# A fused adaLN, Mamba and tree-FFN block: prologue rearranged, residual rows added by TensorE

### What is the reference?

```python
h = _layernorm(x) * (1 + ca) + sa
xp, z = jnp.split(h @ W_in, 2, axis=-1)
u = jax.nn.silu(_causal_depthwise_conv(xp, conv_w, conv_b))
dt_r, Bm, Cm = jnp.split(u @ W_xp, [DT_RANK, DT_RANK + D_STATE], axis=-1)
delta = jax.nn.softplus(dt_r @ W_dt + dt_bias)
# step of the scan: h = exp(delta * A) * h + delta * B * u;  y_t = sum_n h * C
y = _selective_scan(u, delta, -jnp.exp(A_log), Bm, Cm, D_skip)
x = x + ga * ((y * jax.nn.silu(z)) @ W_out)
h = _layernorm(x) * (1 + cb) + sb
gate = jax.nn.sigmoid((h @ Wq.T) @ routers.T)
# leaf_prob: the product of gate or 1 - gate along each of 256 paths
x = x + gb * ((leaf_prob @ leaf_values) @ Wout_w.T + Wout_b)
```

### What does the change do?

The path matrices are made in the prologue, in three pieces, instead of in group 0. The scaling of the tail weights is split: the output weights at step 20 of group 0, the leaf weights at step 10 of group 1. The statistics of groups 2 and 3 are taken in the prologue, between the casts of b, and their reciprocal deviations together. The silu of z runs one group later. Six idle matmuls ahead of the first u products are removed, and part of the gate arithmetic moves behind a copy. For the output product and the leaf product of groups 0 to 6 (leaf: 0 to 5), TensorE starts the PSUM bank with the residual rows through an identity matmul, and ScalarE copies the finished sum over the rows, where VectorE added product and rows.

```diff
-    T_GATE, T_ADD, T_STATS, T_RSTD, T_OFF, T_XHAT = (4, 5), 12, 12, 19, 20, 24
-    U_FIN = 24
+    T_GATE, T_STATS, T_RSTD, T_OFF, T_XHAT = (4, 5), 12, 19, 20, 24
+    NORMS = {2: (4, 3)}
+    NORMS.update({g: (g + 1, g) for g in range(4, GROUPS)})
...
-    W_TURN, W_COPY, W_MUL, W_TAKE, W_SCALE = (3, 7), (5, 9), 10, 12, 20
+    W_TURN, W_COPY, W_MUL, W_TAKE, W_SCALE = (3, 7), (5, 9), 10, 12, (20, 10)
...
-            def make_paths():
-
-                chain(nc.gpsimd.memset(path[:, :, :], 0.0))
-                chain(nc.gpsimd.memset(path[0:1, 1, :], 1.0))
-                for level in range(1, DEPTH):
+            def t_offset(g):
+
+                pool.wait_ge(s_trs, g + 1)
+                nc.gpsimd.tensor_tensor(t_nm[:, :], t_mv[:, :, 0], t_nm[:, :], ALU.mult).then_inc(s_tnm, 1)
+
+            def f_offset(first, end, ready):
+
+                pool.wait_ge(s_frs, ready)
+                nc.gpsimd.tensor_tensor(f_nm[:, first:end, :], f_mv[:, first:end, :, 0], f_nm[:, first:end, :],
+                                        ALU.mult).then_inc(s_fnm, 1)
+
+            def make_paths(first, end):
+
+                for level in range(first, end):
                     nodes = 1 << (level - 1)
                     below = P // nodes // 2
                     for side in range(2):
                         leaves = path[:, side, :].rearrange("p (q i) -> p q i", q=nodes)
                         leaves = leaves[:, :, side * below:(side + 1) * below]
                         picked = nc.gpsimd.affine_select(out=leaves, in_=leaves, compare_op=ALU.not_equal, fill=1.0,
                                                          base=nodes, pattern=[[1, nodes], [0, below]],
                                                          channel_multiplier=-1)
                         if level == DEPTH - 1 and side:
                             picked.then_inc(s_path, 1)
                         else:
                             chain(picked)
 
-            def scale_tail_weights():
-
-                pool.wait_ge(s_wtake, 1)
+            chain(nc.gpsimd.memset(path[:, :, :], 0.0))
+            chain(nc.gpsimd.memset(path[0:1, 1, :], 1.0))
+            make_paths(1, 3)
+            pool.wait_ge(s_fxh, 1)
+            make_paths(3, 5)
+            pool.wait_ge(s_wconv, TAPS)
+
+            chain(nc.gpsimd.memset(neg_ident[:, :], 0.0))
+            nc.gpsimd.affine_select(out=neg_ident[:, :], in_=neg_ident[:, :], compare_op=ALU.not_equal, fill=-1.0,
+                                    base=0, pattern=[[-1, P]], channel_multiplier=1).then_inc(s_negid, 1)
+            chain(nc.gpsimd.memset(sel[:, :, :], 0.0))
+            for first in (B_HI, B_MID, B_LO):
+                for part in range(2):
+                    some = sel[:, part * N // 2:(part + 1) * N // 2, :]
+                    picked = nc.gpsimd.affine_select(out=some, in_=some, compare_op=ALU.not_equal, fill=1.0,
+                                                     base=-first - part * N // 2, pattern=[[-1, N // 2], [0, P]],
+                                                     channel_multiplier=1)
+                    if first == B_LO and part:
+                        picked.then_inc(s_sel, 1)
+                    else:
+                        chain(picked)
+            make_paths(5, DEPTH)
+
+            def scale_output_weights():
+
                 pool.wait_ge(s_gates, 1)
                 pool.wait_ge(s_w, 16 * n_rest)
-                chain(nc.gpsimd.tensor_tensor(leaf_out[:, 1, :], leaf_out[:, 1, :], wo_b[:, :], ALU.add))
-                chain(nc.gpsimd.tensor_tensor(leaf_out[:, 0, :], leaf_out[:, 0, :], wo_b[:, :], ALU.add))
                 for b in range(BATCH):
                     for i in range(2):
-                        nc.gpsimd.tensor_tensor(w_out_g[:, b, i, :], w_out[:, i, :], gate_raw[:, b, 0, :], ALU.mult)
+                        last = nc.gpsimd.tensor_tensor(w_out_g[:, b, i, :], w_out[:, i, :], gate_raw[:, b, 0, :],
+                                                       ALU.mult)
+                last.then_inc(s_wready, 1)
+
+            def scale_leaf_weights():
+
+                pool.wait_ge(s_wtake, 1)
+                for i in range(2):
+                    chain(nc.gpsimd.tensor_tensor(leaf_out[:, i, :], leaf_out[:, i, :], wo_b[:, :], ALU.add))
+                for b in range(BATCH):
+                    for i in range(2):
                         last = nc.gpsimd.tensor_tensor(leaf_out_g[:, b, i, :], leaf_out[:, i, :], gate_raw[:, b, 1, :],
                                                        ALU.mult)
-                last.then_inc(s_wready, 1)
+                last.then_inc(s_lready, 1)
...
-                    if g == 0 and s == W_SCALE:
-                        scale_tail_weights()
-                        make_paths()
-                    if 2 <= m2 < GROUPS and s == N_OFF:
-                        offset(m2, f_mv, s_frs, f_nm, s_fnm)
+                    if g == 0 and s == W_SCALE[0]:
+                        scale_output_weights()
+                    if g == 1 and s == W_SCALE[1]:
+                        scale_leaf_weights()
+                    if m2 in NORMS and s == N_OFF:
+                        f_offset(m2, *NORMS[m2])
                     if 0 <= t < GROUPS and s == T_OFF:
-                        offset(t, t_mv, s_trs, t_nm, s_tnm)
+                        t_offset(t)
...
+            def rstd(var, rs, nm, ready, count, done):
+                act.wait_ge(ready, count)
+                chain(nc.scalar.activation(rs, var, ACT.Ln, bias=eps_col[:, :]))
+                chain(nc.scalar.activation(rs, rs, ACT.Exp, scale=-0.5))
+                nc.scalar.activation(nm, rs, ACT.Copy, scale=-1.0).then_inc(done, 1)
...
-                    if norm and s == N_RSTD:
-                        rstd(m2, f_mv, f_rs, f_nm, s_fvar, s_frs)
+                    if m2 in NORMS and s == N_RSTD:
+                        end = NORMS[m2][0]
+                        rstd(f_mv[:, m2:end, :, 1], f_rs[:, m2:end, :], f_nm[:, m2:end, :], s_fvar, end, s_frs)
                     if norm and s == N_XHAT:
                         if m2 > 2:
                             wait_job(act, "f", "tr", 0, m2 - 1)
-                        normalise(m2, f_rs, f_nm, s_fnm, m2 - 1, f_xhat, s_fxh)
+                        normalise(m2, f_rs[:, m2, :], f_nm[:, m2, :], s_fnm, max(1, m2 - 2), f_xhat, s_fxh)
...
-                    if front and s == F_SILU:
-
-                        wait_read(act, "f", "xp", 1, f)
-                        u_part = zu[:, f % 2, HALVES:, :]
-                        nc.scalar.activation(u_part, u_part, ACT.Silu).then_inc(s_silu, 1)
-                        for fz in (0, 1) if f == 1 else (f,):
-                            wait_read(act, "f", "z", 1, fz)
-                            z_part = zu[:, fz % 2, 0:HALVES, :]
-                            nc.scalar.activation(z_part, z_part, ACT.Silu).then_inc(s_zsilu, 1)
+                                                 ACT.Copy).then_inc(s_read["f"], 1)
+                    if g >= 0 and s == F_SILU:
+                        if front:
+
+                            wait_read(act, "f", "xp", 1, f)
+                            u_part = zu[:, f % 2, HALVES:, :]
+                            nc.scalar.activation(u_part, u_part, ACT.Silu).then_inc(s_silu, 1)
+
+                        wait_read(act, "f", "z", 1, g)
+                        z_part = zu[:, g % 2, 0:HALVES, :]
+                        nc.scalar.activation(z_part, z_part, ACT.Silu).then_inc(s_zsilu, 1)
                         nc.scalar.preload_act_table_set("natural_log_exp_and_others")
...
+                    for name, g2, here in (("out", t, tail), ("ff", u, leaf)):
+                        if here and s == read_step("t", name, 0):
+                            wait_job(act, "t", name, 0, g2)
+                            nc.scalar.activation(xs[:, g2 * TILES:(g2 + 1) * TILES, :],
+                                                 job("t", name, 0, g2)[1][:, :].rearrange("p (i d) -> p i d", d=DM),
+                                                 ACT.Copy).then_inc(s_read["t"], 1)
...
                 gate_products()
-                keep_warm_on(dA[2], 6)
                 pe.wait_ge(s_h0, 1)
                 u_product(0)
...
+            def add_rows(bank, g):
+
+                nc.tensor.matmul(bank[:, :], ident[:, :],
+                                 xs[:, g * TILES:(g + 1) * TILES, :].rearrange("p i d -> p (i d)"),
+                                 start=True, stop=False, skip_group_check=True)
...
+                        add_rows(bank, g)
                     for i in tiles:
                         for hh in range(HALVES):
                             last = nc.tensor.matmul(bank[:, i * P:(i + 1) * P], ygT[:, hh, i * P:(i + 1) * P],
-                                                    w_out_g[:, b, hh, :], start=hh == 0, stop=hh == HALVES - 1)
```

(98 more changed lines are left out.)

### What did one profiled run look like?

How to read it: one execution, slowest core, us unless ns; L and a number is a source line. 1 busy time by engine, 2 the same in 40 slices (tenths; PEclk the granted TensorE clock), 3 DMA queues, 4 the chain that set the end, 5 groups by cost and what they waited for, 6 DMA issues and landing times. The chain is left out here.

```text
span 510.9 us, 6652 instructions
## 1 busy us (share of the span) xinstructions
PE 407.7 (80%) x2111; PEld 283.5 (55%) x2143; DVE 460.8 (90%) x550; ACT 368.4 (72%) x673; POOL 427.0 (84%) x238
## 2 busy tenths in 40 slices
PE   8979652797679967997979787996789786666787
PEld 5437331575556745584647555673547554554554
DVE  5889694899999999999999999998899989999961
ACT  2378972378876998588967998698766896448654
POOL 2549788999999889998899899989799889989700
PEclk9999885799779988898989988999889997796999
DMA  7484033220262008300453008300722027300001
GB/s 176 135 276 163 1 105 147 103 83 1 89 268 83 1 6 308 125 23 1 147 208 104 1 25 330 104 2 0 261 95 103 1 65 291 103 2 1 21 1 41
DMA packets 23714, 51.06 MB, mean 100 GB/s; under 512 B 4473, under 2 KB 13824, under 8 KB 19584
## 3 DMA queue, kind: packets, MB, share of 16 engines
q1 hardware_dynamic: 23680, 50.64, 28.9%
HBM read 48.01 MB, written 2.62 MB: 99 GB/s over the span
## 5 line engine op out<-in xcount | busy, mean ns | idle before, releaser
L568 POOL TENSOR_TENSOR hc<-h,c_rows 128x1024 f32<-128x1024 f32 x126 | 296.0, 2363 | 30.8 <-DVE h L1291 24.0
L1291 DVE TENSOR_TENSOR_SCAN h<-dA,state,dbu 128x512 f32<-128x512 f32 x192 | 233.4, 1264 | 3.8 <-ACT dA L656 3.8
L656 ACT ACTIVATE dA<-delta,a_neg 128x512 f32<-128x512 f32 x256 | 173.9, 686 | 55.7 <-DVE h L1291 54.9
L1070 PE MATMUL yb<-ident,hc 128*128 128x128 f32 x1024 | 162.4, 295 | 26.6 <-POOL hc L568 24.2
L1070 PEld LDWEIGHTS yb<-ident,hc 128*128 128x128 f32 x1024 | 136.9, 154 | 77.4 <-issue 49.3
L1304 DVE TENSOR_TENSOR dbu<-du,bb 128x1024 f32<-128x1024 f32 x88 | 105.5, 1199 | 7.6 <-PE bb L1095 2.6
L555 POOL TENSOR_TENSOR dbu<-du,b_rows 128x1024 f32<-128x1024 f32 x40 | 94.5, 2363 | 4.3 <-DMA b_rows<-bc_dram 4.3
L1291 DVE TENSOR_TENSOR_SCAN h<-dA,dbu 128x512 f32<-128x512 f32 x64 | 74.1, 1204 | 10.0 <-POOL dbu L555 6.6
L1095 PE MATMUL bb<-b_parts,sel 128*128 128x512 bf16 x63 | 27.3, 433 | 45.1 <-DVE dbu L1304 44.3
L976 PE MATMUL mf<-f_hT,w_conv 128*128 128x512 f32 x112 | 53.4, 601 | 1.8 <-ACT zu L715 1.2
L1095 PEld LDWEIGHTS bb<-b_parts,sel 128*128 128x128 bf16 x88 | 9.0, 102 | 63.3 <-DVE dbu L1304 34.5
(11 more groups left out here) (200 smaller groups left out, 529.1 us busy)
## 6 DMA issues: line engine op xcount, KB each, us to landing
c_rows<-bc_dram SPq DMA_DIRECT2D x32, 1024.0 KB, 7.4
b_rows<-bc_dram SPq DMA_DIRECT2D x40, 256.0 KB, 9.0
xs<-in_L_attn_x_dram SPq DMA_DIRECT2D x8, 256.0 KB, 3.8
out_dram<-xs SPq DMA_DIRECT2D x7, 256.0 KB, 5.8
ygT<-in_L_attn_conv_w_dram SPq DMA_DIRECT2D x1, 512.0 KB, 5.0
bc_dram<-xd SPq DMA_DIRECT2D x8, 64.0 KB, 1.6
probT<-in_L_wmod_dram SPq DMA_DIRECT2D x1, 384.0 KB, 3.9
w_in<-in_L_attn_W_in_dram SPq DMA_DIRECT2D x1, 256.0 KB, 4.1
```

The lines of the kernel that those rows point to most:

```text
L568: nc.gpsimd.tensor_tensor(hc[:, pair % RC, :, :], h[:, pair % RH, :, :], c_rows[:, q, n % NQ, :].unsqueeze(1).broadcast_to([P, HALVES, T]) ...
L656: nc.scalar.activation(dA[ke % RD][:, :], delta[:, ge % 2, half, :], ACT.Exp, scale=a_neg[:, half, n:n + 1]).then_inc(s_dA, 1)
L1070: last = nc.tensor.matmul(bank[:, tile], hc[:, pair % RC, half, tile], ident[:, :], start=False, stop=n == N - 1, is_transpose=True, skip_ ...
L1291: v.tensor_tensor_scan(h[:, pair % RH, half, :], dA[k % RD][:, :], dbu[:, pair % RW, half, :], start, ALU.mult, ALU.add).then_inc(s_scan, 1)
```

### What were the times without the change?

| | before |
|---|---|
| median of 3 runs | 511.05 us (510.07 to 511.46) |
| time of the profiled execution | 512.9 us, span 510.9 us |
| VectorE busy | 460.8 us (90%) |
| GpSimd busy | 427.0 us (84%) |
| TensorE matmul busy | 407.7 us (80%) |
| ScalarE busy | 368.4 us (72%) |
| mean granted clock of TensorE, share of full speed | 0.903 |
| first scan starts | 32.41 us |

### What was expected?

The prediction took VectorE, 90% busy, to set the pace, with ScalarE, GpSimd and TensorE each able to hold it up. Savings of 9 + 1 + 3.5 + 1.2 + 7 less 10.5 made 11 us: 500 us, range 490 to 506.

### Did it help?

The edit saved 2.5% of the run time.

The kernel after takes 498.81 us (median of 4 runs, 497.85 to 499.32) against 511.25 us before, timed beside it. The ratio is 0.9752, with a 95% interval of 0.9715 to 0.9788: 12.4 us, or 2.5%, less.

The account below looks back on a forecast made before the run.

Parts of the forecast that it names:

- Group 0: First group: VectorE's waits on GpSimd for dbu and du shrink, about 9 us saved; one silu fewer on ScalarE, perhaps 1 us.
- The start: Before the first scan: idle matmuls go and group 2's statistics move between b casts, limited by VectorE's chain; 3.5 us saved.
- Statistics of group 3: These statistics also leave VectorE's scan stream, saving 1.2 us.
- The leaf add: Leaf product's residual add leaves VectorE six times, with 3.2 us of waits on TensorE: 7 us saved.
- The output add: VectorE's 0.68 us add goes, but statistics wait for a ScalarE copy: 1.6 us lost in six groups, 1 in the last.
- the last group: Output product's residual add there: statistics waiting for the ScalarE copy were to cost 1 us.
- The sum of the residual part: Both residual adds leaving VectorE: minus 7 us for the leaf product, plus 10 to 11 us for the output product.
- The other side: Slower, near 518 us, if GpSimd's pieces still stalled VectorE 9 us and leaf copies 1.6 us each; chance of slower 0.04.
- 487 us: Whole kernel's time if the tail's statistics never waited for the ScalarE copy; no separate chance given.

### Why was the prediction right, and which steps missed?

The prediction said 500 us, within 490 to 506, and the kernel takes 498.81. The main cause of the gain is that GpSimd's long run left group 0. With the path matrices and all of the scaling put back there, and the rest of the change kept, the kernel took 508.70 us, 9.9 us more than with the whole change, of 12.4 us gained (by the ratios to the kernel before, 0.9928 against 0.9752, it is about 9 us), and VectorE waited 7.0 us for dbu, which a scan reads, and 2.4 us for du, which dbu is made from, behind that run. Made in the prologue, the matrices cost little: with them back in group 0 the first scan started at 29.84 us, only 0.2 us earlier.

**Group 0: right.** The prediction took 6.6 us and 2.5 us of VectorE's waits on GpSimd, and about 1 us for the silu that left the group's ScalarE block: 10 us. From the first scan of group 0 to that of group 1 it became 10.4 us less. The longest wait for an exponential there, at the silu block, fell from 2.81 to 1.85 us, close to the 1 us.

**The start: direction right, size off.** The prediction took 3.5 us; the first scan starts 2.4 us earlier. The statistics of group 2, about 1.2 us, came as forecast: du and dbu start 1.92 us apart before and 0.72 us after. The missed step is the worth of the 2.70 us of idle matmuls, set at some 2.2 us and limited by VectorE. The first b cast, which reads a TensorE product and leads to the first dbu, starts at 24.14 us before and at 23.01 us after, 1.1 us earlier. This is its line before:

```profile
24.14 0.69 DVE L1257 CAST b_parts<-mf 128x512 bf16<-128x512 f32 x1 [1.04 <-PE mf L906]
```

The limit by VectorE was right: its wait of 1.04 us is gone, and its own work ahead of that cast ended at 23.10 us before and 23.09 us after. TensorE would have allowed little more: its product ended at 24.10 us before and 22.89 us after, because without the idle matmuls the first u product started 2.16 us earlier but took 4.56 us where it had taken 3.60. With the six put back in the kernel after, it took 3.60 us again and the first scan started 1.55 us later, so there they are worth about 1.6 us.

**Statistics of group 3: right.** One set, about 1.2 us, did leave the scan stream. The group that now runs without one is group 4, since every group up to 3 still takes one set at step 19.

**The leaf add: right in the rows.** The six adds (4.1 us) and their waits on TensorE (3.2 us) are both gone: 7.3 us where 7 were forecast. Timed directly it came out larger: 500.38 us with both adds on VectorE, 490.00 us with the leaf add alone taken off it, 10.4 us apart. The four times with both adds scatter from 496.44 to 501.29 us, so this size is loose; in the profile of the slowest of them the waits ahead of the leaf adds were 4.2 us, and VectorE waited 2.6 us longer ahead of dbu.

**The output add: mechanism right, size too large.** The prediction said that the statistics would wait for a ScalarE copy behind the silu block (the silus with a table load on either side) and an exponential, and lose 1.6 us in six groups and 1 us in the last, 10.5 us. That wait exists: 12.2 us in six groups, 2 us each, against seven adds of 0.68 us that left, which makes 7.4 us. Timed directly it cost 8.8 us: 498.81 us against 490.00 us with this add alone back on VectorE. The 1.4 us between the two lie in no single wait and stay open. The six groups came close to the forecast: by the profiles of these two kernels they lost 1.3 to 1.7 us each, 9.2 us in all. In group 3 it was 1.3 us: statistics had started 0.72 us behind the start of the add, and now start 1.9 us behind the end of dbu, and ScalarE ran about 0.3 us less far behind VectorE than before, which the prediction took as fixed. The step that failed is the last group. There was no wait there, since only one silu stands in ScalarE's block, so the add was pure gain: 0.5 us less where 1 us more was forecast.

**The sum of the residual part** was thus near zero, not the loss of 3.5 us that 7 gained and 10.5 lost would give. With both adds back on VectorE the kernel took 500.38 us, not to be told from 498.81. The rest of the stream, from the first scan of group 1 to the end, became 1.6 us shorter: 7.4 lost, 7.3 and 1.2 gained by the rows, and about 0.5 us more, since VectorE waited 2.2 us less ahead of dbu and 1.6 us more for exponentials.

**The other side did not come.** The prediction named 518 us if GpSimd's scattered pieces still stalled VectorE and the leaf copies did too. No wait of VectorE on GpSimd stands in its list any more, and the leaf copies cost VectorE none. Its 487 us, if the statistics never waited, does not come out of its own terms: without the loss of 10.5 us they give 489 us, and 485 us with the seven adds counted as a gain as well. Nor did removing that wait alone give it: with the statistics two steps later the kernel took 495.52 us, because the next scan then waited for an exponential behind the same block, 1.39 us in group 3.

Two terms were off in size in opposite directions, the start by 1.1 us too much gain and the output add by 1.7 us too much loss; the total is close partly for that reason.

### What carries over to other kernels?

Work that is taken off the busiest engine is a gain only where that engine was not about to wait anyway, and a loss where its successor now stands in another engine's queue behind a longer block: read which instruction releases the next one there, in program order, before you move anything. Long runs of one-off set-up work belong where no other engine waits behind them; here 16 operations for the path matrices and ten for the scaling, in one run in the middle of the stream, cost VectorE over 9 us. When a change has several parts, time the parts: one half of the residual move was worth keeping, the other cost 8.8 us.

### What did the runs show of the hardware?

TensorE ran its first large matmuls after a stretch of small ones at half the rate. These are the first six of the eight weight loads of the first u product in the kernel after, one for each matmul record:

```profile
11.53 0.55 PEld L905 LDWEIGHTS dA<-f_hT,w_conv 128*128 128x128 f32 x2
12.59 0.34 PEld L905 LDWEIGHTS dA<-f_hT,w_conv 128*128 128x128 f32 x1 [0.52 <-issue]
13.45 0.30 PEld L905 LDWEIGHTS dA<-f_hT,w_conv 128*128 128x128 f32 x1 [0.52 <-issue]
13.99 0.19 PEld L905 LDWEIGHTS dA<-f_hT,w_conv 128*128 128x128 f32 x1 [0.24 <-issue]
14.42 0.19 PEld L905 LDWEIGHTS dA<-f_hT,w_conv 128*128 128x128 f32 x1 [0.24 <-issue]
```

The loads at 12.59 and 13.45 are 0.86 us apart, those at 13.99 and 14.42 0.43 us, a factor of two, as between the levels of 1.2 and 2.4 GHz. The granted clock reads 1.00 for the whole stretch, so here the spacing shows the slow start and the clock row does not. What came before were products of 2 to 128 columns. The idle matmuls did no work for the result, but they had passed through that slow stretch in place of the u product.

The idle matmuls of 512 columns in bf16, in the kernel that had them put back, are 0.43 us apart as well (loads at 12.29, 12.72, 13.14 and 13.57). The Trainium skill, "TensorE: Matmul & The Clock Gate", section "Wait — 56ns, not 53.3ns?", has 426.7 ns from start to start at 512 columns for the cold array and 215.7 ns for the warm one; the spacing of 0.43 us agrees with the first.

A switch of ScalarE's table cost 1.28 us and no more: in the kernel after, the last silu of group 3 ends at 217.81, the load runs from 217.82 to 219.10, and the exponential starts at 219.12. The Trainium skill, "ScalarE: Activation LUTs", section "What ACT_TABLE_LOAD costs", adds a drain of about 1.38 us to the load for every switch. This trace shows no such gap on either side of that load, and the measurement decides: the two loads of the silu block are 2.6 us of its length.
